# Group norm and linear attention over 16 images: a new order of the same operations, without a loop

### What does this kernel compute?

```
# x: 16 x 512 x 64 x 64, float32; n = 4096 pixels, D = 64
xn = group_norm(x, 32 groups)                 # mean and variance of 16 channels x 4096 pixels
q  = Wq xn + bq ; k = Wk xn + bk              # D x n
v  = Wv xn + bv                               # 512 x n
vk = einsum('bcn,bdn->bcd', v, k)             # 512 x D, a sum over all pixels
out = gamma * einsum('bcd,bdn->bcn', vk, q) + xn
return x + out
```

### What was edited?

The loop over images is written out. The projections of a tile are issued during the tile before it, those of an image's first tile between two images, with the last two sums of the image before; `product_j` follows them and `product_vk` stands in step 0. Sums run two steps behind. Outputs lie in steps 1 to 16, statistics in steps 6 to 25. GpSimd takes the low part in 20 of 32 steps (before 15). The gather of `ps_S`, the high part of VK, and the copies of the transposed weights move from VectorE to ScalarE. Wv is transposed ahead of the first projection into four banks; x is loaded ahead of the weights.

```
+    RING = 4
+    LAG = 2
+    STEP_OUT = 1
+        UNITS_AT[STEP_OUT + u // 2].append(u)
+    STEP_MEANS = 25
+        STATS_AT[6 + n if n < 11 else 17 + (n - 11) * 3 // 7].append((n // CC, n % CC))
+    LOW_BY = [BY_DVE if s % 4 == 0 or s >= 27 else BY_POOL for s in range(STEPS)]
+    STEP_K0 = 26
+    STEP_K1 = 28
+    STEP_FOLD = 29
...
 # SyncE
-            sp.dma_start(W_nat[0:D, :], Wq).then_inc(s_weights, 16)
-            sp.dma_start(W_nat[D:P, :], Wk).then_inc(s_weights, 16)
+            for r in range(PARTS):
+                load(0, r)
+            sp.dma_start(W_nat[0:D, :], Wq).then_inc(s_weights, 16)
+            sp.dma_start(W_nat[D:P, :], Wk).then_inc(s_weights, 16)
...
 # TensorE
-            for k in range(2):
-                statistics_product(0, k)
-            periods(pe, period)
+            group_means(0)
+            group_variances(0)
+            transpose_wv()
+            for p in range(IMAGES + 1):
+                if p == IMAGES:
+                    x_kT(p - 1, STEPS - 2)
+                    x_kT(p - 1, STEPS - 1)
+                    product_j(p - 1)
+                    product_vk(p - 1)
+                    for u in range(UNITS):
+                        output_unit(p - 1, u)
+                    break
+                project(p, 0, 0)
+                if p > 0:
+                    x_kT(p - 1, STEPS - 2)
+                project(p, 0, 1)
+                if p > 0:
+                    x_kT(p - 1, STEPS - 1)
+                project(p, 0, 2)
+                folded_biases(p)
+                project(p, 0, 3)
+                if p > 0:
+                    product_j(p - 1)
                 for s in range(STEPS):
+                    t, j = s // CHUNKS, s % CHUNKS
+                    if t + 1 < TILES:
+                        project(p, t + 1, j)
+                    transpose_x(p, s)
+                    if j == 0:
+                        transpose_k(p, t)
+                    if s == 0 and p > 0:
+                        product_vk(p - 1)
+                    if s >= LAG:
+                        x_kT(p, s - LAG)
+                    if p > 0:
+                        for u in UNITS_AT[s]:
+                            output_unit(p - 1, u)
+                    if s == STEP_KSUM:
+                        k_sums(p)
+                    if s == STEP_K0 and p + 1 < IMAGES:
+                        group_means(p + 1)
+                    if s == STEP_K1 and p + 1 < IMAGES:
+                        group_variances(p + 1)
...
 # VectorE, within an image
+                q_low(p, 0)
+                if p > 0:
+                    normalise_sum(p - 1)
                 for s in range(STEPS):
+                    if LOW_BY[s] == BY_DVE:
+                        xT_low(p, s)
+                    if j == 0:
+                        kT_low(p, t)
+                    if j == CHUNKS - 1 and t + 1 < TILES:
+                        q_low(p, t + 1)
+                    if s == 0 and p > 0:
+                        vk_low(p - 1)
+                    if p > 0:
+                        for u in UNITS_AT[s]:
+                            result(p - 1, u)
+                    if p + 1 < IMAGES:
+                        for tile, chunk in STATS_AT[s]:
+                            tile_stats(p + 1, tile, chunk)
+                        if s == STEP_MEANS:
+                            means(p + 1)
+                        if s == STEP_K0:
+                            deviations(p + 1)
+                        if s == STEP_K1:
+                            group_variance(p + 1)
```

More of the change, by code:

```diff
@@ L49, in bass_groupnorm_linear_attention @@
     Q_OWN = 4
[L50 to L57, removed]
+    RING = 4
+    LAG = 2
+    assert 2 * D == P and CC == CHUNKS and STEPS == 32
     UNITS = TILES * CC
@@ L61, in bass_groupnorm_linear_attention @@
     LOAD_LAG = 2
[L62 to L70, removed]
-    for n in range(UNITS):
[L72 to L90, removed]
@@ L94, in bass_groupnorm_linear_attention @@
[L94 to L97, removed]
-    BY_DVE, BY_POOL = range(2)
[L102 to L108, removed]
+    STEP_OUT = 1
@@ new lines, in bass_groupnorm_linear_attention @@
+    UNITS_AT = [[] for _ in range(STEPS)]
+    for u in range(UNITS):
+        UNITS_AT[STEP_OUT + u // 2].append(u)
+    STEP_MEANS = 25
+    STATS_AT = [[] for _ in range(STEPS)]
+    for n in range(UNITS):
+        STATS_AT[6 + n if n < 11 else 17 + (n - 11) * 3 // 7].append((n // CC, n % CC))
+    assert not any(STATS_AT[STEP_MEANS + 1:])
+    RESIDUAL_AT = [[] for _ in range(STEPS)]
+    LATE_RESIDUAL_AT = [[] for _ in range(STEPS)]
+    for n in range(UNITS):
+        if n < 13:
+            RESIDUAL_AT[n + 4].append(n)
+        elif n < 18:
+            RESIDUAL_AT[18 + 2 * (n - 13)].append(n)
+        elif n < 21:
+            RESIDUAL_AT[27 + n - 18].append(n)
+        else:
+            LATE_RESIDUAL_AT[[0, 0, 0, 0, 0, 1, 1, 2, 2, 3, 3][n - 21]].append(n)
@@ L215, in bass_groupnorm_linear_attention @@
         s_xTlo = [sem("s_xTlo_dve"), sem("s_xTlo_pool")]
-        s_sum = sem("s_sum")
-        s_ring = sem("s_ring")
-        s_free = sem("s_free")
+        s_gather = sem("s_gather")
+        s_j = sem("s_j")
+        s_norm = sem("s_norm")
+        s_vk = sem("s_vk")
+        s_vkhi = sem("s_vkhi")
+        s_vklo = sem("s_vklo")
+        s_unit = sem("s_unit")
+        s_out = sem("s_out")
         s_res = sem("s_res")
@@ L226, in bass_groupnorm_linear_attention @@
         block = ctx.enter_context(nc.Block())
+        SMALL_LOADS = 4
+        SCALE = 4
+        STAT = 2
+        TAKEN = 3
+        PRODUCTS = 4
         def tile_no(p, t):
@@ L233, in step_no, with unit_no, low_no, q_tile @@
             return p * STEPS + s
+        def unit_no(p, u):
+            return p * UNITS + u
+        def low_no(p, s):
+            return p * LOW_BY.count(LOW_BY[s]) + LOW_BY[:s].count(LOW_BY[s])
+        def q_tile(p, t):
+            return q_own[p % 2][:, t, :] if t < Q_OWN else q_shared[:, t - Q_OWN, :]
+        def out_banks(p):
+            return ps_ring + ps_qk if p == IMAGES - 1 else ps_ring
         def settle(eng):
             eng.sem_inc(s_passed, 1)
[L240 to L281, removed]
         def wait_count(eng, s, value):
-            if not is_int(value) or value > 0:
+            if value > 0:
                 eng.wait_ge(s, value)
@@ L297, in part, with load @@
                 return array[:, c:c + PART, t * TN:(t + 1) * TN]
-            def load(p, buffer, r):
-                sp.dma_start(part(X[buffer], r), part(x_v[p], r)).then_inc(s_x[buffer][r], 16)
+            def load(p, r):
+                sp.dma_start(part(X[p % 2], r), part(x_v[p], r)).then_inc(s_x[p % 2][r], 16)
             for r in range(PARTS):
[L303 to L310, removed]
+                load(0, r)
@@ new lines, in _ @@
+            sp.dma_start(W_nat[0:D, :], Wq).then_inc(s_weights, 16)
+            sp.dma_start(W_nat[D:P, :], Wk).then_inc(s_weights, 16)
+            with nc.allow_non_contiguous_dma(reason="one bias per partition"):
+                sp.dma_start(b_raw[0:D, :], bq.rearrange("(p a) -> p a", a=1)).then_inc(s_small, 16)
+                sp.dma_start(b_raw[D:P, :], bk.rearrange("(p a) -> p a", a=1)).then_inc(s_small, 16)
+                sp.dma_start(gamma_col[:, :], gamma.rearrange("(a n) -> a n", a=1).to_broadcast([P, 1]))\
+                    .then_inc(s_small, 16)
@@ L311, in _ @@
             sp.dma_start(Wv_nat, Wv.rearrange("(o p) c -> p o c", p=P)).then_inc(s_wv, 16)
+            sp.dma_start(bv_all, bv.rearrange("(a n) -> a n", a=1).to_broadcast([P, C])).then_inc(s_small, 16)
             sp.wait_ge(s_wc, CC + 1)
             for r in range(PARTS):
[L315 to L322, removed]
+                load(1, r)
@@ L323, in period @@
+            for p in range(IMAGES):
                 for r in range(PARTS + LOAD_LAG):
                     if r < PARTS:
[L326 to L333, removed]
+                        sp.wait_ge(s_out, unit_no(p, (r + 1) * PART))
+                        sp.dma_start(part(out_v[p], r), part(X[p % 2], r)).then_inc(s_y[r], 16)
+                    if p + 2 < IMAGES and r >= LOAD_LAG:
+                        sp.wait_ge(s_y[r - LOAD_LAG], (p + 1) * 16)
+                        load(p + 2, r - LOAD_LAG)
@@ L401, in xT_low, with split_bv @@
                 pool.wait_ge(s_xTwhole, low_no(p, s) + 1)
-                j = s % CHUNKS
+                j = s % RING
                 nc.gpsimd.tensor_tensor(xT_lo[:, j, :], xT_whole[:, :], xT_hi[:, j, :].bitcast(f32),
                                         ALU.subtract).then_inc(s_xTlo[BY_POOL], 1)
[L406 to L411, removed]
-                for s in range(STEPS):
-                    if not (is_int(p) and p == IMAGES - 1):
-                        if s == STEP_SCALE + 2:
-                            fold(p + 1, 1 - parity)
-                    if s == STEP_KSUM + 4:
-                        ksum_times_beta(p, parity)
```

(237 more changed lines are left out.)

305 lines of the change are left out of this document (77 added, 228 removed).

### What did one profiled run look like?

One profiled execution on the slowest core, in us unless ns is written; L12 is line 12 of the kernel. 1 busy time (PEld: TensorE's weight loads), 2 busy tenths in 40 slices (PEclk: granted clock), 3 DMA queues, 4 the chain that ended last, 5 costly groups with the idle time before them and its releaser, 6 DMA issues.

```text
span 1412.2 us, 23575 instructions
## 1 busy us (share of the span) xinstructions
PE 1347.0 (95%) x6148; PEld 889.5 (63%) x6148; DVE 1037.8 (73%) x1831; ACT 661.7 (47%) x1217; POOL 772.0 (55%) x978
## 2 busy tenths in 40 slices
PE   0999999999999999999999999999999999999997
PEld 0666666566665666656666666666666666666663
DVE  6485968679595795958779496884968769596656
ACT  0564544545454454544545345454454445445450
POOL 2474655646456464646646466564656636566460
PEclk9999999999999999999999999999999999999998
DMA  7423909358191663909457192762909449092326
GB/s 282 163 76 121 357 16 343 122 176 301 66 354 59 242 235 117 358 12 319 151 191 286 41 352 86 258 220 96 358 27 315 161 149 328 35 353 90 150 90 238
DMA packets 140543, 271.76 MB, mean 192 GB/s; under 512 B 8560, under 2 KB 8560, under 8 KB 140400
## 3 DMA queue, kind: packets, MB, share of 16 engines
q1 hardware_dynamic: 140400, 270.04, 53.6%
HBM read 135.79 MB, written 134.22 MB: 191 GB/s over the span
## 4 chain that ended last, share of the span: by engine, by line
PE 82%; DVE 10%; issue 4%; ACT 1%; SPq 1%; DMA 1%; DVEq 0%; POOL 0%; ACTq 0%; POOLq 0%
PE ps_qk L577 28%; PE ps_xT L589 13%; PE ps_S L620 8%; PE ps_ring L678 8%; PE ps_ring L674 8%; PE ps_S L621 7%; DVE bn L778 4%; PE ps_ring L647 4%; PE ps_kT L605 3%; DVE xT_lo L837 2%; ACT xT_hi L494 1%; DVE mv L791 1%; PE ps_ring L632 1%; PE ps_ring L703 1%; SPq L300 1%
## 5 line engine op out<-in xcount | busy, mean ns | idle before, releaser
L403 POOL TENSOR_TENSOR xT_lo<-xT_whole,xT_hi 128x512 fp32r<-128x512 f32 x240 | 307.9, 1283 | 516.0 <-ACT xT_whole L501 513.5
L494 ACT ACTIVATE xT_hi<-ps_xT 128x512 fp32r<-128x512 f32 x512 | 305.9, 597 | 513.6 <-PE ps_S L621 465.3
L577 PE MATMUL ps_qk<-X,W_fold 128*128 128x512 f32 x1024 | 529.7, 604 | 1.2 <-POOL W_fold L367 1.2
L589 PEld LDWEIGHTS ps_xT<-identity,X 128*128 128x128 f32 x2048 | 255.8, 142 | 247.8 <-issue 237.0
L385 POOL TENSOR_SCALAR X<-X,scale_a,beta 128x512 f32<-128x512 f32 x512 | 390.9, 775 | 9.3 <-POOL scale_a L372 9.0
L880 DVE TENSOR_TENSOR X<-ps_ring,X 128x512 f32<-128x512 f32 x496 | 328.6, 684 | 67.7 <-PE ps_ring L678 64.0
L778 DVE BATCH_NORM_STATS2 bn<-X 128x6 f32<-128x512 f32 x512 | 323.6, 680 | 4.1 <-DMA X<-in_x_dram 3.4
L589 PE MATMUL ps_xT<-identity,X 128*128 128x128 f32 x2048 | 311.0, 275 | 0.0
L837 DVE TENSOR_TENSOR xT_lo<-ps_xT,xT_hi 128x512 fp32r<-128x512 f32 x272 | 185.6, 682 | 158.8 <-ACT xT_hi L494 157.6
L620 PE MATMUL ps_S<-xT_hi,kT_hl 128*128 128x512 f32 x512 | 235.3, 460 | 18.3 <-issue 16.5
L577 PEld LDWEIGHTS ps_qk<-X,W_fold 128*128 128x128 f32 x1024 | 189.6, 192 | 56.0 <-issue 17.7
(11 more groups left out here) (81 smaller groups left out, 898.3 us busy)
## 6 DMA issues: line engine op xcount, KB each, us to landing
X<-in_x_dram SPq DMA_DIRECT2D x256, 512.0 KB, 5.8
out_dram<-X SPq DMA_DIRECT2D x256, 512.0 KB, 4.5
X<-in_L_conv_Wv_dram SPq DMA_DIRECT2D x1, 1024.0 KB, 12.8
xT_whole<-in_L_conv_bv_dram SPq DMA_DIRECT2D x1, 256.0 KB, 6.3
X<-in_L_conv_Wq_dram SPq DMA_DIRECT2D x1, 128.0 KB, 2.5
X<-in_L_conv_Wk_dram SPq DMA_DIRECT2D x1, 128.0 KB, 2.7
b_raw<-in_L_conv_bq_dram SPq DMA_DIRECT2D x1, 0.2 KB, 6.0
b_raw<-in_L_conv_bk_dram SPq DMA_DIRECT2D x1, 0.2 KB, 5.9
```

What stands on the lines that cost most here:

```text
L403: nc.gpsimd.tensor_tensor(xT_lo[:, j, :], xT_whole[:, :], xT_hi[:, j, :].bitcast(f32), ALU.subtract).then_inc(s_xTlo[BY_POOL], 1)
L494: nc.scalar.activation(xT_hi[:, s % CHUNKS, :], ps_xT[s % 2][:, :], ACT.Copy).then_inc(s_xThi, 1)
L577: mm = nc.tensor.matmul(ps_qk[t % 2][:, :], W_fold[parity][:, c, :], X[parity][:, c, t * TN:(t + 1) * TN], start=(c == 0), stop=(c == CC - 1))
L589: last = nc.tensor.transpose(ps_xT[s % 2][:, c * P:(c + 1) * P], X[parity][:, c, s * P:(s + 1) * P], identity[:, :])
```

### What were the times without the change?

| | |
|---|---|
| time, median of three | 1414.44 us |
| profiled execution: its span | 1412.2 us |
| TensorE busy with matmuls | 1347.0 us (95%) |
| VectorE, GpSimd, ScalarE busy | 1037.8, 772.0, 661.7 us |
| HBM read and written | 135.79 and 134.22 MB |
| mean granted clock of TensorE | 0.991 |
| chain that ended last: PE, DVE, issue | 82%, 10%, 4% of the span |

### What was expected?

TensorE was taken to set the pace, its matmuls unchanged, so only its waits could shrink: 1414.4 - 18 (loop) - 4 (first image) - 3 (start) = 1389, and 2 us less at the end: 1387 us, range 1368 to 1408.

### Faster or slower?

The changed kernel takes 1511.95 us (median of four runs, 1510.72 to 1512.26), against 1414.35 us before: 1.07 times as long, interval 1.068 to 1.0721. The change made the kernel slower by 97.6 us. In later sets of runs the kernel before took 1414.64 and 1414.62 us, so that times of different sets can be set against each other.

What follows compares the result with a forecast made beforehand.

Steps and rivals of the forecast that it cites:

- The loop over the images: TensorE's unexplained idle at each image's first sum, 16.5 us, and some 2 us of slower matmuls go: 18 us less.
- The end of an image: Between images: earlier statistics gain, the Wv product waits about 1 us an image; taken to cancel for fifteen later images.
- strongest way to a slower kernel: Steps 17 to 25: bunched statistics plus Wv wait lose 2.5 us more an image, 37 us, giving 1424; slower: 0.09.
- the wait at the Wv product: Behind the projections, the product with Wv waits for normalised sums, about 1 us an image.
- The first image: At its end, with neither Wv product nor outputs in it, earlier statistics should gain about 4 us.
- The start: First load: x ahead of the weights ends the statistics' 2.84 us wait for x; 3 us less expected.
- The end: End of the kernel: two sums are left instead of four, 2 us less.

### Why was the prediction wrong?

The prediction was 1387 us and faster; the kernel took 1511.95 us. **The main cause: in VectorE's order the low part of q stands ahead of the outputs and statistics of its step, and there it waits for TensorE and ScalarE to make that same q, 202 us in all within the steps of the images, where the kernel before waited 12.4 us. With this one operation moved behind the outputs and statistics, and nothing else, the kernel took 1434.63 us, 77.3 us less.** What waits behind it is what TensorE needs: the outputs, whose banks come free late (59.7 us of waiting weight loads, 7.2 us with the operation moved), and the statistics, whose means come late (43.6 us of waiting, 25.7 us with the operation moved). TensorE's granted clock was down behind that wait in all fifteen later images, and in five of them with the operation moved, which is part of the gain. In the kernel before, the low part of q was issued a step after its high part and hardly waited.

The Trainium skill says in "PSUM — Partial Sum Buffer", section "Engine vs sequencer instructions", that the queues of ScalarE, VectorE and GpSimdE are strict FIFO. The trace agrees: VectorE idled 2.57 us in front of the low part of q with finished outputs behind it.

The parts of the prediction, point by point:

- The loop over the images, taken to cost 18 us: the mechanism was right and the size too small. Written out alone, without the rest of the change, the kernel before took 1388.56 us: 26 us less, its 16.5 us of unexplained idle time gone and the granted clock at 1.00 in a stretch where it had been 0.98.
- The end of an image: the prediction set earlier statistics, with fewer other operations around them, against a wait of about 1 us for the normalised sums ahead of the product with Wv, and put the fifteen later images at nothing ("I let the two cancel"). This is the step that failed. It weighed amounts and did not follow VectorE's order against the time at which its inputs come; in its place the runs showed the waits at the low part of q, worth 77.3 us. Measured against the kernel before without its loop, the rest of the change costs 1511.95 - 1388.56 = 123.4 us, some 8 us for each of the fifteen later images.
- The prediction's strongest way to a slower kernel named statistics that bunch in an image's late steps, and the wait at the Wv product, for 37 us. The late statistics were the right place, with under a third of the size and half of the reason; the wait at the Wv product is small, 7.1 us in all against 1.0 us before. Spreading the same statistics evenly over the steps gained 38.1 us, leaving out half of the pixels that they read gained 62.4 us, moving the low part of q gained 77.3 us. Each of the three shortens the wait for the means (from 43.6 us to between 21.7 and 25.7) and with it the fall of the clock behind it, so they overlap and cannot be added.
- The clock of TensorE was not in the sum at all for this place. In the 6.6 us behind each wait of 2.9 us for the means, the granted clock was 0.50 to 0.55 in eleven images and 0.74 to 0.76 in four. With TensorE kept at work through the wait by unused matmuls, the granted clock was 1.00 in the image looked at, and the kernel took 1482.04 us, 29.9 us less.
- The first image, put at 4 us less: it lost. From its product for the biases to that of the second image it took 72.5 us (36.6 to 109.1), before 67.5 us (39.7 to 107.2). With the low part of q moved it still took 71.4 us, so most of this loss has another cause, which stays open.
- The start, put at 3 us less: 2.11 us, since the first projection began at 33.98 and not at 36.09 us.
- The end, put at 2 us less because two sums are left there in place of four: nothing. From the last product for the biases to the end it took 117.5 us, before 117.3 us.

That GpSimd took more of the low parts of x is no main cause: with 13 low parts an image on GpSimd in place of 20, and the others on VectorE, the kernel took 1509.45 us. No run changed the two steps by which the sums follow; TensorE's matmuls of the sums waited 2.9 us in all for GpSimd.

What stays open: with the low part of q moved, the kernel is still 46 us slower than the kernel before without its loop (1434.63 against 1388.56). Its trace shows 25.7 us of waiting for the means, with VectorE working without a gap there, a granted clock of 0.74 for 6.6 us behind that wait in five images of fifteen, and 7.1 us of waiting for the normalised sums ahead of the Wv product, in the changed order. How the rest divides was not measured, nor the low part of q and the spread statistics changed together. The copies moved from VectorE to ScalarE, the place of the Wv product and the place of the outputs were not put back by themselves in any run.

### What carries over to other kernels?

When a schedule is rewritten, walk through the order of each in-order engine and ask of each operation when its input comes; an engine that is busy 64% of the time can still be the one that sets the pace, if something early in its order waits for something late elsewhere. Put an operation whose input is made in the same step behind those whose inputs are already there. And change one thing at a time where one can: writing out the loop alone was worth 26 us, and the new order hid it.

### What did the runs show of the hardware?

- The loop of seven rounds cost 26 us in all. The profile shows idle time of TensorE at it in six places, at every second image, of 2.7 to 3.0 us each and 16.5 us together; by the time without the loop that is some 4.3 us for each place.
- A wait of TensorE costs more than its length. After 2.9 us of waiting, 6.6 us followed at a granted clock of 0.50 to 0.55 in eleven images of fifteen, that is near the lower level of 1.2 of 2.4 GHz; taking away the fall of the clock alone was worth 2.0 us an image. With waits of 1.6 to 1.7 us, in the kernel with the low part of q moved, it was 0.74 over the same 6.6 us in five images of fifteen and 1.00 in the others. With waits of at most 1.5 us, in the kernels whose statistics read half of the pixels or are spread evenly, the mean granted clock was 0.998 and 0.997. The Trainium skill, in "TensorE: Matmul & The Clock Gate", section "What's actually happening", names the same two levels and says that activity releases the throttle; the trace agrees, with 1.00 where the wait was filled with matmuls.
- Unused work made the kernel faster: three extra products in each of fifteen images, 41.0 us of TensorE's busy time in all, filled its wait and took 29.9 us off the kernel's time.
